# Layer-0 attention over heads as small block products on TensorE, and part of the pivot chain moved into layer 1

### Which function is being tuned?

```python
# layer 0: each token attends over its own 16 heads of 9 features
attn = jnp.einsum('nthd,ntkd->nthk', q * scale, k)      # 16 x 16 per token
attn = jax.nn.softmax(attn, axis=-1)
out = jnp.einsum('nthk,ntkd->nthd', attn, v)
out = out.transpose(0, 2, 1, 3).reshape(n, t, d)        # heads ahead of tokens
x = x + gate_msa * (out @ proj_w + proj_b)
# layer 1 and the last layer: the usual attention over the 32 tokens of a sequence
# rotation, between layers 1 and 2
U, _ = jnp.linalg.qr(P)                                 # 144 x 64
R = expm(A)                                             # 64 x 64, one per sequence
x = x + jnp.einsum('btd,nd->btn', z @ R - z, U)         # z = x @ U
```

### Which lines change?

Layer 0's scores and values become block products on TensorE. VectorE transposes 32 x 32 blocks of q, k and v, so that every token's 9 x 16 blocks stand on partitions; TensorE then makes 128 products of 32 x 16 (depth 9) for a tile's scores and 64 of 32 x 16 (depth 32) for its values, two tokens to a block by zero padding. The probabilities are normalised before the product and transposed on VectorE. ScalarE copies the values to the layout that the projection takes, with the projection's rows reordered on the host, so the transposes of `o` and the trip through DRAM go. GpSimd no longer forms products; it clears pads and spreads v over two columns. The tokens of layer 0's qkv are taken in a permuted order in the transposes ahead of it.

The stages of layer 0 now hold two chain steps each (33 steps are done at its attention's end instead of 45), and layer 1's attention loop two per stage until the chain ends. The order within a stage changes as well.

```diff
 ROW2 = P
 KR = 80
 CH_START, CH_QKV, CH_MOD, CH_GATES = 3, 1, 3, 1
-CH_SUM, CH_EXPM, CH_TAIL, CH_L1 = 2, 2, 0, 0
-
-ISD_STEP = 1 + (PAIR_STEPS + 1 - CH_START - 4 * CH_QKV - CH_MOD - CH_SUM - CH_GATES) // (CH_SUM + CH_EXPM)
-assert ISD_STEP <= T
+CH_HEADS, CH_L1 = 2, 2
+
+QZW = 2 * HEADS
+QZ = (TOK + 1) * QZW
+VPW = (DH + 1) * QZW
+
...
-
-            for t in range(T):
-                sp.wait_ge(heads_out, t + 1)
-                for b in range(B):
-                    sp.dma_start(o_dram[B * t + b].rearrange("h t d -> t h d"),
-                                 o_heads[TOK * b:TOK * b + TOK, t % 2].rearrange("p (h d) -> p h d", h=HEADS)
-                                 ).then_inc(o_stored, 16)
-                sp.wait_ge(o_stored, 16 * B * (t + 1))
-                if t >= 2:
-                    sp.wait_ge(oT_ps, t - 1)
-                sp.dma_start(o[:, t % 2, :], o_dram.rearrange("n h t d -> (n h t d)").rearrange(
-                    "(i p f) -> i p f", p=P, f=D)[t]).then_inc(o_back[t % 2], 16)
...
+                            mm = pe.matmul(dst, xn[:, t, c * C:(c + 1) * C],
+                                           ident[:].rearrange("p (j q s) -> p q j s", q=B, s=4), start=True, stop=True)
+                        else:
+                            mm = pe.transpose(dst, xn[:, t, c * C:(c + 1) * C], ident[:, :])
                 mm.then_inc(xnT_ps, 1)
 
             def rotate():
...
-                def sum_products(t):
-
-                    pe.wait_ge(qk_prod, t + 1)
+                def head_scores(t):
+
+                    pe.wait_ge(qk_heads, t + 1)
                     if t < 2:
                         pe.wait_ge(v_sb, 2)
                     else:
                         pe.wait_ge(sub_done, t - 1)
-                    for d in range(DH):
-                        mm = pe.matmul(ps[:, t % 2, 0:HEADS * HEADS], ident[:, :],
-                                       prod_slot[t % 2][:, d * HEADS * HEADS:(d + 1) * HEADS * HEADS],
-                                       start=d == 0, stop=d == DH - 1)
-                        chain(share(CH_SUM, d, DH))
+                    kt = kd[:, t % 2].rearrange("p (t h) -> p t h", h=HEADS)
+                    for m in range(HEADS):
+                        for tau in range(2):
+                            tok = m // 2 * 4 + tau * 2 + m % 2
+                            col = tok * QZW + HEADS * (1 - tau)
+                            for c in range(B):
+                                row = slice(TOK * c, TOK * c + DH)
+                                mm = pe.matmul(ps[TOK * c:TOK * c + TOK, t % 2, m * HEADS:(m + 1) * HEADS],
+                                               qz[row, t % 2, col:col + QZW], kt[row, tok, :],
+                                               start=tau == 0, stop=tau == 1)
                     mm.then_inc(s_ps, 1)
+
+                def head_values(t):
+
+                    pe.wait_ge(heads_norm, t + 1)
+                    pe.wait_ge(v_heads, t + 1)
+                    if t:
+                        pe.wait_ge(gated1, t)
+                    else:
+                        pe.wait_ge(gate_sb, T)
+                    vt = vb[:, t % 3].rearrange("p (j s n) -> p j s n", s=2, n=TOK)
+                    for j in range(8):
+                        for tau in range(2):
+                            for c in range(B):
+                                row = slice(TOK * c, TOK * c + TOK)
+                                mm = pe.matmul(ps[row, 2, (tau * 8 + j) * HEADS:(tau * 8 + j + 1) * HEADS],
+                                               vt[row, j, tau, :],
+                                               probsT[row, t % 2, j * TOK + tau * HEADS:j * TOK + (tau + 1) * HEADS],
+                                               start=True, stop=True)
+                    mm.then_inc(o_ps, 1)
+
+                def head_project(t):
+                    pe.wait_ge(oT_sb, t + 1)
+                    if t == 0:
+                        pe.wait_ge(ld_w[n], 16 * 3)
+                    for c in range(2):
+                        mm = pe.matmul(ps[:, 2, 0:D], oT0[:, t % 2, c, :], wp[:, 0, c, :], start=c == 0, stop=c == 1)
+                    mm.then_inc(pr_ps, 1)
 
...
                 for st in range(0 if n else ATT0):
                     if 0 <= st - 3 < T:
-                        o_transpose(st - 3)
-                    if st < T:
-                        sum_products(st)
-                    if 0 <= st - 3 < T:
-                        project(st - 3)
+                        head_project(st - 3)
                     if st == 0:
                         for i in range(T):
                             spread_gates(i)
                             chain(share(CH_GATES, i, T))
-                    elif st < EXPM:
-                        for i, e in enumerate(EXPM_AT[st]):
-                            expm(e, share(CH_EXPM, i, len(EXPM_AT[st])))
-                    else:
-                        chain(CH_TAIL)
+                    chain(1)
+                    if st < T:
+                        head_scores(st)
+                    if 0 < st < EXPM:
+                        for e in EXPM_AT[st]:
+                            expm(e, 0)
+                    chain(1)
+                    if 0 <= st - 2 < T:
+                        head_values(st - 2)
...
-                def sum_probs(t):
+                def split_qk(t):
+
+                    v.wait_ge(qkv_sb, t + 1)
+                    if t == 0:
+                        v.wait_ge(pads_zero, 1)
+                    if t >= 2:
+                        v.wait_ge(s_ps, t - 1)
+                    v.transpose(qz[:, t % 2, HEADS:HEADS + TOK * QZW].rearrange("p (t w) -> p w t", w=QZW)[:, 0:HEADS, :],
+                                windows(qkv[:, t, 0:D], HEADS, DH))
+                    v.transpose(kd[:, t % 2].rearrange("p (t h) -> p h t", h=HEADS),
+                                windows(qkv[:, t, D:2 * D], HEADS, DH)).then_inc(qk_heads, 1)
+
+                def split_v(t):
+
+                    v.wait_ge(v_padded, t + 1)
+                    if t >= 3:
+                        v.wait_ge(o_ps, t - 2)
+                    count = DH + 1 if t < 3 else DH
+                    v.transpose(vb[:, t % 3].rearrange("p (t d) -> p d t", d=HEADS)[:, 0:count, :],
+                                vpad[:, t % 2, 0:count * QZW].rearrange("p (d w) -> p d w", w=QZW)).then_inc(v_heads, 1)
+
+                def normalise_probs(t):
 
                     v.wait_ge(exp_done, t + 1)
-                    link(v.tensor_reduce(rowmax[:, t % 2, :], by_head(probs[:, t % 2, :]), AX.X, ALU.add))
+                    p = by_head(probs[:, t % 2, :])
+                    link(v.tensor_reduce(rowmax[:, t % 2, :], p, AX.X, ALU.add))
                     link(v.reciprocal(rinv[:, t % 2, :], rowmax[:, t % 2, :]))
-
-                def weigh_heads(t):
-
-                    prod = prod_pv[t % 2].rearrange("p (h d k) -> p h d k", h=HEADS, d=DH)
+                    link(v.tensor_tensor(p, p, rinv[:, t % 2, :].unsqueeze(2).to_broadcast([P, HEADS, HEADS]), ALU.mult))
                     if t >= 2:
-                        v.wait_ge(o_stored, 16 * B * (t - 1))
-                    v.wait_ge(pv_prod, t + 1)
-                    dst = o_heads[:, t % 2].rearrange("p (h d) -> p h d", h=HEADS)
-                    for i in range(2):
-                        hs = slice(HC * i, HC * i + HC)
-                        link(v.tensor_reduce(dst[:, hs], prod[:, hs], AX.X, ALU.add))
-                        chain(share(CH_EXPM, i, 2))
-                    v.tensor_tensor(dst, dst, rinv[:, t % 2, :].unsqueeze(2).to_broadcast([P, HEADS, DH]),
-                                    ALU.mult).then_inc(heads_out, 1)
+                        v.wait_ge(o_ps, t - 1)
+                    v.transpose(probsT[:, t % 2, 0:HEADS * HEADS],
+                                probs[:, t % 2, 0:HEADS * HEADS]).then_inc(heads_norm, 1)
...
                 for st in range(0 if n else ATT0):
 
-                    if 1 <= st <= T:
-                        sum_probs(st - 1)
-                    if st < T:
-                        chain(CH_SUM)
-                        shift_scores(st)
                     if 0 <= st - 3 < T:
                         gate1(st - 3)
-                    if 1 <= st <= T:
-                        weigh_heads(st - 1)
-                    elif st == 0:
+                    if st == 0:
                         chain(CH_GATES)
-                    elif st < EXPM:
-                        chain(CH_EXPM)
-                    else:
-                        chain(CH_TAIL)
+                    chain(1)
+                    if st < T:
+                        split_qk(st)
+                        split_v(st)
+                    if 0 <= st - 1 < T:
+                        shift_scores(st - 1)
                     if st == 0:
...
+                    chain(1)
+                    if 0 <= st - 2 < T:
+                        normalise_probs(st - 2)
...
```

(109 more changed lines are left out.)

49 lines of the change are left out of this document (22 added, 27 removed).

### What did one profiled run look like?

One profiled execution on the slowest core, in us unless ns is written; L12 is line 12 of the kernel. 1 busy time (PEld: TensorE's weight loads), 2 busy tenths in 40 slices (PEclk: granted clock), 3 DMA queues, 4 the chain that ended last, 5 costly groups with the idle time before them and its releaser, 6 DMA issues.

```text
span 547.7 us, 8503 instructions
## 1 busy us (share of the span) xinstructions
PE 392.0 (72%) x3201; PEld 261.0 (48%) x3201; DVE 358.2 (65%) x1134; ACT 127.9 (23%) x222; POOL 165.7 (30%) x167
## 2 busy tenths in 40 slices
PE   4599966427272685465799678477688938887797
PEld 3355745326162574454345554255335724455447
DVE  6642358999999798984546885877655163576311
ACT  1021123000010111120233003675221303673230
POOL 3101684370816454501101423501300112142102
PEclk9995677657575876876699959689999958899599
DMA  9705600001010101010000030000000000000001
GB/s 207 154 1 127 133 0 2 7 5 12 1 12 0 12 7 12 7 14 11 0 0 2 1 81 1 0 2 2 1 0 2 1 0 0 1 4 1 1 0 43
DMA packets 26952, 11.88 MB, mean 22 GB/s; under 512 B 22120, under 2 KB 25696, under 8 KB 26832
## 3 DMA queue, kind: packets, MB, share of 16 engines
q1 hardware_dynamic: 25708, 10.69, 9.7%
q10 hardware_dynamic: 1204, 0.66, 0.6%
HBM read 9.64 MB, written 1.70 MB: 21 GB/s over the span
## 4 chain that ended last, share of the span: by engine, by line
PE 44%; DVE 42%; issue 5%; ACT 4%; POOL 2%; DMA 1%; SPq 0%; DVEq 0%; POOLq 0%; ACTq 0%
PE ps L267 10%; PE ps L268 8%; DVE fcol L708 7%; DVE fcol L723 6%; PE ps L280 4%; PE ps L517 4%; PE ps L657 4%; PE ps L426 3%; DVE kexp L984 3%; PE ps L345 3%; PE ps L546 2%; DVE xn L848 2%; DVE rowmax L951 1%; DVE Pm L711 1%; PE ps L356 1%
## 5 line engine op out<-in xcount | busy, mean ns | idle before, releaser
L1289 POOL TENSOR_TENSOR x<-x,delta 128x144 f32<-128x144 f32 x48 | 23.5, 493 | 124.0 <-DVE delta L1008 65.6
L280 PE MATMUL ps<-W,ident 64*64 64x66 f32 x128 | 17.9, 276 | 54.1 <-DVE W L726 53.7
L280 PEld LDWEIGHTS ps<-W,ident 64*64 64x64 f32 x128 | 12.9, 172 | 65.9 <-DVE W L726 60.0
L267 PE MATMUL ps<-xmT,w 128*128 128x512 f32 (+1 forms) x60 | 35.4, 674 | 8.3 <-DVE xmT L863 8.3
L1314 POOL TENSOR_TENSOR kexp<-probs,qkv 128x2304 f32<-128x2304 f32 x4 | 24.4, 6093 | 47.2 <-ACT probs L1208 47.2
L1352 POOL COPY vexp<-qkv 32x144 f32<-32x144 f32 x64 | 24.0, 375 | 43.4 <-ACT qkv L1159 39.7
L1208 ACT ACTIVATE probs<-probs 128x512 f32<-128x512 f32 (+1 forms) x24 | 13.5, 561 | 97.3 <-DVE probs L955 87.3
L1314 POOL TENSOR_TENSOR hT<-probs,qkv 128x2304 f32<-128x2304 f32 x4 | 24.4, 6097 | 35.5 <-ACT probs L1208 29.9
L657 PE MATMUL ps<-w,hT 128*128 128x144 f32 (+1 forms) x240 | 34.7, 304 | 0.0
L426 PE MATMUL ps<-ident,xn 128*72 128x128 f32 x96 | 18.9, 363 | 21.0 <-DVE xn L848 17.3
L1159 ACT COPY qkv<-ps 128x432 f32<-128x432 f32 x24 | 12.2, 517 | 90.5 <-PE ps L268 90.5
(11 more groups left out here) (174 smaller groups left out, 927.1 us busy)
## 6 DMA issues: line engine op xcount, KB each, us to landing
kexp<-rot_w_dram SPq DMA_DIRECT2D x1, 2560.0 KB, 19.5
w<-fc_w_dram SPq DMA_DIRECT2D x6, 360.0 KB, 5.9
hT<-ada_w_dram SPq DMA_DIRECT2D x3, 540.0 KB, 6.4
wq<-qkv_w_dram SPq DMA_DIRECT2D x3, 270.0 KB, 5.5
x<-x_in_dram ACTq DMA_DIRECT2D x1, 576.0 KB, 7.5
o_scratch<-kexp SPq DMA_DIRECT2D x32, 18.0 KB
o<-o_scratch SPq DMA_DIRECT2D x8, 72.0 KB, 1.9
out_dram<-x SPq DMA_DIRECT2D x2, 288.0 KB, 2.4
```

Of the source, the lines that this page charges most:

```text
L267: pe.matmul(dst, lhs(0, k0), rhs(0, k0), start=True, stop=False)
L280: mm = pe.matmul(ps[0:R, 7, ROW2 * i:ROW2 * i + stop - k], ident[0:R, k + i:k + i + 1].to_broadcast([R, R]), src[:, k:stop], start=True, s ...
L1289: g.tensor_tensor(x[:, t, :], x[:, t, :], delta[:, t % 4, :], ALU.add).then_inc(done, 1)
```

### What were the times without the change?

| | |
|---|---|
| time of the profiled execution | 549.85 us (its span in the profile 547.7 us) |
| TensorE matmul busy (PE) | 392.0 us, 72% |
| VectorE busy (DVE) | 358.2 us, 65% |
| GpSimd busy (POOL) | 165.7 us, 30% |
| ScalarE busy (ACT) | 127.9 us, 23% |
| mean granted TensorE clock | 0.81 |

### Did it help?

New time over old: 1.0745, so slower.

The changed kernel takes 589.95 us (median of 4 runs, 586.46 to 592.33) against 548.45 us before: a ratio of 1.0745, 95% interval 1.0688 to 1.0802. It is slower by 41 us. The profiled execution has a span of 587.8 us, 40.1 us more than before.

A forecast was written before the change was run, and what follows sets the result against it. The prediction took VectorE, nine tenths busy, to bound layer 0's attention. It summed -24 us in layer 0, +36 us in layer 1's loop and -8 us in its tail to +4 us: 552 us, 80% between 528 and 574 us.

The forecast's parts named there:

- The step that failed: the price of a stage of layer 0: Layer 0's attention: about 18 us a stage, longer closing stages, so layer 0's MLP starts about 24 us earlier.
- split: Layer 0's stage: preparing q and k between chain step and scores, priced at about 1.2 us.
- the stage is one loop: Layer 0's stage: chain step, q and k, scores, exponential, chain step, normalisation, values, copy, projection in sequence, 18 us.
- The removed collisions: Layer 0's attention: GpSimd's 6.09 us products stretch VectorE instructions from 0.2 to 4.79 us; some 60 us with neighbours.
- The numbers of small products: Layer 0's scores, 256 records, and values, 128, at 15 ns each: 3.9 and about 2.0 us.
- Layer 1: Its attention loop receives 19 chain steps, about 2.1 us each: plus 36 us, against some 8 us won in its tail.
- The way to the other side: Layer 0's stage: VectorE and TensorE overlap better, 15 us each, saving 20 us more, near 532 us; no chance of its own.
- The clock as a rival: Layer 0's scores and values: more than 3.9 and 2.0 us where the clock is low; no size or chance given.

### Why was the prediction wrong?

The prediction was 552 us, slower by a little, as the sum of -24 us in layer 0, +36 us in layer 1's loop and -8 us in its tail. The direction was right, with a chance of 0.50 given to it; the size was not: the kernel takes 590 us. The cause of the 41 us is the new attention of layer 0, which puts nearly all work of a stage into one line. With the chain steps at the same places, the old attention lets layer 0's MLP start at 224.1 us and the new one at 266.2 us, 42 us later; with the steps of the kernel before, 264.4 us and 304.2 us. Moving the steps alone, on the old attention, left the kernel at 545.99 us (ratio 0.9966, 0.9936 to 0.9995).

- **The step that failed: the price of a stage of layer 0.** The prediction added up a stage of 18 us from a loop through the engines, and had the MLP start 24 us earlier; it starts 1.8 us later, and the five middle stages took 21.3 to 23.2 us, 22.1 us in the mean. Taking 12 steps out is worth 38 to 40 us by itself, with the old attention (264.4 to 224.1 us) as with the new one (304.2 to 266.2 us); the prediction's 24 us thus left 14 to 16 us for what the new attention costs, and it costs 42 us. Of the stage read in the trace (23.0 us, from one broadcast to the next), by term, measured against assumed: exponential 6.5 against 2 to 4 us, scores with the gap in them 5.0 against 3.9, split 1.95 against 1.2, normalisation 1.7 against 1.5, chain steps 1.6 each against 1.55, values 1.95 against 2.0, broadcasts, copy and projection 2.75 against 4. The exponential is the largest miss, and the trace of the kernel before had its price: 37.9 us for 896 records there, 5.4 us for the 128 of this stage. The assumed terms add up to 17.7 to 19.7 us, so the 18 us also took the low end.
- **That the stage is one loop was right.** Time that two runs took out of it came back in full. Moving the transposes of q and k a stage ahead took 25.3 us of waits from TensorE and brought layer 0's MLP forward by 26.1 us (kernel 560.5 us). Replacing a tile's 192 small products by 8, which leaves out most of their results, took 40.5 us of TensorE's time (and 1.0 us of the exponential), and the MLP came 42.4 us earlier (544.74 us). The 55.5 us of small products and the 59.2 us in which TensorE waits for VectorE stand one behind the other, since TensorE's program has the scores of a tile, the exponential, the broadcast and the values of another tile in that order, and scores and values each wait for a result of VectorE made just before.
- **The removed collisions did not reach the time.** That VectorE's eliminations would fall from 1.4 to 1.6 us to 0.2 us held. The prediction warned that removing them "does not bring all of that". VectorE has 81 us less to do in layer 0's stages, and they are as long as before, with 12 chain steps fewer; of VectorE's idle time there 49.4 us are waits for a broadcast behind scores and exponential. With the old attention and two steps a stage, the blocked instructions still took 58 us and the stages were shorter, because more ran at once: in 149.1 us TensorE was busy for 92.4, VectorE for 129.9 and GpSimd for 81.8 us, in the changed kernel's 189.2 us for 109.4, 84.7 and 18.7 us. No run removes the collisions alone, so what they are worth by themselves stays open.
- **The numbers of small products.** The prediction took 15 ns a record from a product 40 columns wide, and 193 records in 2.79 us agree. That is in part luck: the 15 ns were read at a clock of 1.00, where these smaller products take less (256 records in 2.33 us at a clock of 1.00, 9 ns each), and the stage ran at 0.50 in its scores. Not foreseen was a gap of 1.0 to 1.5 us inside each tile's scores, 10.1 us in all, for which the profile shows no wait. The Trainium skill, page "TensorE: Matmul & The Clock Gate", section "Part 3: Packing small matmuls — row/col tiling", has small products at different tile positions run concurrently. The trace is in line with that, without showing the overlap of two products itself: the 64 value products of a tile, 128 records, take 1.26 us with the waits filled by idle products, 20 ns a product.
- **Layer 1.** Predicted were +36 us in the loop and -8 us in the tail. From its first score product to layer 1's MLP the loop took 82.0 us instead of 43.0, so +39.0, and the tail -5.7 us: mechanism and size were about right. With the old attention and the steps moved, the loop took 82.2 us, so it belongs to the moved steps, and layer 0 gives it back in both kernels. Put at nothing was the rest of layer 0 ahead of the loop, +4.3 us; the clock fell there from 0.86 to 0.78, and with idle products in TensorE's waits of layer 0's stages it was 0.88 in that stretch, which took 5.5 us less.
- **The way to the other side** was a stage of 15 us and 532 us. With the transposes moved ahead, the five middle stages measured 17.5 to 19.4 us, with few products 15.2 to 16.8 us; the first alone is not enough, and the second leaves results out.
- **The clock as a rival.** It is not settled. The granted clock in layer 0's stages was 0.60, against 0.70 before and 0.77 with the old attention and the steps moved, and the exponential took 44.2 us in all against 37.9 us before. Filling TensorE's waits with idle products raised the mean to 0.72, and layer 0's MLP still started at 267.8 us (kernel 585.08 us); but in scores and exponential of the stage read, the clock stayed at 0.52 and 0.55. Where that run reached 1.00, 256 score records took 2.33 us instead of some 3.9, and 128 of the exponential 3.95 us instead of 6.5. With these, and the 1.26 and 0.76 us that values and projection took there, TensorE's products in layer 0 would be some 37 us shorter, an estimate that no run shows (30.9, 44.2, 14.5 and 10.3 us less eight, seven, eight and eight times these). So the new attention costs the 42 us, through a loop in which little overlaps; how much of them is the low clock in that loop stays open.

### What carries over to other kernels?

When work moves from a busy engine to another, ask first whether the new order still lets both work at once: write the stage's instructions of each engine in program order and follow who waits for whom, because freed time on the old bottleneck is worth nothing if the next instruction of the in-order engine waits for it. Prepare operands a stage ahead of the products that read them; here that alone was worth 29 of the 41 us. Take the price of work that the change leaves in place, here the exponential, from the trace at hand. And where a change does two things, price each on the other's old version: the totals of the stretches (+2 and +43 us) named the wrong half, and the four combinations of old and new named the right one.

### What was not expected of the hardware?

- In the changed kernel 256 records of small score products never ran through without a gap: after 142 to 219 of them TensorE stood for 1.0 to 1.5 us, in every tile, with no wait in the profile. With idle products in the waits one tile ran all 256 in one go, and TensorE then stood for 1.7 us after 7 records of the exponential; so the gap does not belong to the score products as such. The cause wasn't tried.
- A transpose of 128 x 512 float32 values in 32 x 32 blocks on VectorE took 1.0 us, and one of 128 x 256 took 0.45 us.
- Idle products between the waits raised the mean granted clock of layer 0's stages (0.60 to 0.72), but not where it would have counted: the exponential's 128 records behind a tile's small score products still took 6.48 us at 0.55, and 3.95 us in a closing stage without scores ahead of them, at 1.00.
